# The low half of an expert's weights: one GpSimd operation or four quarters

**Profile.** How to read it: one execution, slowest core, us unless ns; L and a number is a source line. 1 busy time by engine, 2 the same in 40 slices (tenths; PEclk the granted TensorE clock), 3 DMA queues, 4 the chain that set the end, 5 groups by cost and what they waited for, 6 DMA issues and landing times. The chain is left out here.

```text
span 2580.9 us, 50111 instructions
## 1 busy us (share of the span) xinstructions
PE 2288.8 (89%) x18646; PEld 1818.6 (70%) x18646; DVE 1732.7 (67%) x3311; ACT 1450.5 (56%) x2504; POOL 1071.6 (42%) x1011
## 2 busy tenths in 40 slices
PE   3879999999999994889999999999982988888886
PEld 1446888888888872446888888888872655555554
DVE  3893667766767664892666767767662777777765
ACT  2345566666666662344666666666661655544553
POOL 0243344444545460233344544445462334344432
PEclk9999999999999997999999999999995999999998
DMA  2000000100110012000000100010023132323311
GB/s 87 28 30 9 10 18 18 34 18 18 34 34 18 18 50 75 32 31 3 10 18 18 34 18 27 26 34 18 18 69 103 40 81 88 99 81 101 99 35 21
DMA packets 87769, 103.17 MB, mean 40 GB/s; under 512 B 30733, under 2 KB 65814, under 8 KB 87532
## 3 DMA queue, kind: packets, MB, share of 16 engines
q1 hardware_dynamic: 71980, 69.66, 9.2%
q0 software_dynamic: 13376, 30.34, 4.2%
q10 hardware_dynamic: 2176, 0.01, 0.0%
HBM read 59.14 MB, written 45.21 MB: 40 GB/s over the span
## 5 line engine op out<-in xcount | busy, mean ns | idle before, releaser
L681 PE MATMUL ps<-arena 128*128 128x256 f16 (+4 forms) x3136 | 896.8, 286 | 74.8 <-DVE arena L1624 42.4
L683 PE MATMUL ps<-arena 128*128 128x256 f16 (+4 forms) x3136 | 895.8, 286 | 0.0
L682 PE MATMUL ps<-arena 128*128 128x256 f16 (+4 forms) x3136 | 895.8, 286 | 0.0
L999 POOL TENSOR_TENSOR arena<-arena 128x512 f16<-128x512 f32 x512 | 557.9, 1093 | 675.1 <-ACT arena L1041 667.8
L1030 ACT ACTIVATE arena<-ps 128x512 f32<-128x512 f32 x512 | 306.0, 598 | 506.4 <-PE ps L683 504.7
L1195 PE MATMUL ps<-arena 128*128 128x257 f16 x2048 | 560.8, 274 | 10.3 <-ACTq L711 10.3
L1197 PE MATMUL ps<-arena 128*128 128x257 f16 x2048 | 557.8, 272 | 0.0
L1196 PE MATMUL ps<-arena 128*128 128x256 f16 x2048 | 557.3, 272 | 0.0
L1092 DVE TENSOR_TENSOR arena<-ps,arena 128x512 f32<-128x512 f32 x480 | 330.6, 689 | 328.7 <-ACT arena L1030 326.8
L681 PEld LDWEIGHTS ps<-arena 128*128 128x128 f16 (+1 forms) x3136 | 308.7, 98 | 178.8 <-issue 55.7
L1035 ACT ACTIVATE arena<-arena,score 128x512 f32<-128x512 f32 x512 | 365.5, 714 | 1.5 <-DVE arena L1080 1.3
(11 more groups left out here) (239 smaller groups left out, 2619.2 us busy)
## 6 DMA issues: line engine op xcount, KB each, us to landing
token_rows<-arena SPq DMA_DIRECT2D x16, 1026.0 KB
arena<-in_L_ffn_w SPq DMA_DIRECT2D x16, 1024.0 KB, 13.7
arena<-in_xT SPq DMA_DIRECT2D x16, 512.0 KB, 4.0
residual_rows<-arena SPq DMA_DIRECT2D x16, 512.0 KB, 2.9
arena<-residual_rows SPq DMA_DIRECT2D x16, 512.0 KB, 4.4
out_tokens<-arena SPq DMA_DIRECT2D x16, 512.0 KB
arena<-token_rows,arena POOLq DMA_INDIRECT x88, 4.0
out_tokens<-arena POOLq DMA_INDIRECT x88
```

The costliest lines, as they stand in the source:

```text
L681: nc.tensor.matmul(out, x_hi, y_hi, start=start and i == 0, stop=False)
L682: nc.tensor.matmul(out, x_hi, y_lo, start=False, stop=False)
L683: last = nc.tensor.matmul(out, x_lo, y_hi, start=False, stop=stop and i == len(parts) - 1)
L999: pool.tensor_tensor(g.pl[:, v % RING], kept(v), g.ph[:, v % RING], ALU.subtract).then_inc(s.p_lo2, 1)
```

**Timings so far.**

| | before |
|---|---|
| time, median of 3 | 2581.79 us |
| the profiled execution, time | 2582.72 us |
| its span | 2580.9 us |
| TensorE matmul busy | 2288.8 us, 89% |
| VectorE busy | 1732.7 us, 67% |
| ScalarE busy | 1450.5 us, 56% |
| GpSimd busy | 1071.6 us, 42% |
| mean granted TensorE clock | 0.957 of full |

**Task.**

```python
buf = jnp.zeros((E, C, D)).at[idx, pos_safe].set(x, mode='drop')   # E = 8 experts, D = 256, C = 1281 tokens each
hmid = jax.nn.relu(jnp.einsum('ecd,edf->ecf', buf, w1) + b1[:, None, :])   # F = 1024
ybuf = jnp.einsum('ecf,efd->ecd', hmid, w2) + b2[:, None, :]
y_tok = ybuf[idx, pos_g] * (prb * kept)[:, None]
```

**Change tried.** The subtraction that makes a low half is issued as four subtractions, each over 512 of the 2048 elements of every partition: for `w1` half of one of its two planes, for `w2` two of its eight. Only the last one raises `w_low`. The values are the same.

```diff
                 raw, hi, lo = ((g.w1_raw, g.w1_hi, g.w1_lo), (g.w2_raw, g.w2_hi, g.w2_lo))[which]
-                pool.tensor_tensor(lo[:, half], raw[:], hi[:, half], ALU.subtract).then_inc(s.w_low, 1)
+                for c in range(4):
+                    if which == 0:
+                        at = (slice(None), c // 2, slice(c % 2 * F // 2, (c % 2 + 1) * F // 2))
+                    else:
+                        at = (slice(None), slice(c * FC // 4, (c + 1) * FC // 4))
+                    part = pool.tensor_tensor(lo[:, half][at], raw[at], hi[:, half][at], ALU.subtract)
+                part.then_inc(s.w_low, 1)
```

**Outcome.** The edit cost 1.2% of the run time.

| | before | after |
|---|---|---|
| time, median | 2583.73 us | 2615.36 us (2611.36 to 2619.89) |
| ratio of the times | | 1.0123, 95% interval 1.0098 to 1.0147 |
| span of the profiled execution | 2580.9 us | 2613.3 us |
| mean granted TensorE clock | 0.957 | 0.948 |

What follows compares the result with a forecast made beforehand. The GpSimd chain of low halves and scatters was taken to bound TensorE in the expert stage. With every passage 4 + 14 - 10 = +8 us, with none +4; +4 was taken: 2586 us, range 2575 to 2599.

Steps and rivals of the forecast that it cites:

- TensorE is bound by the GpSimd chain there: Expert stage: TensorE cannot begin the next expert before GpSimd's second low half; it waited 16.0 us over six.
- a stall saved inside it is lost again at its end: First low half: the 2.63 us stop of TensorE, if avoided, returns at the wait for the second half.
- the engines exclude each other both ways: Low halves: if so, VectorE's operations of 0.56 and 1.2 us enter between GpSimd's quarters.
- up to three passages: First low half: VectorE operations entering between quarters, about 2 us each expert, 14 us for seven.
- 0.28 us more for each half: Each of 14 low halves: four quarters take 4.36 us against 4.08, together 4 us.
- 18 us forecast: GpSimd chain of the low halves: 4 us for longer quarters and 14 us for VectorE's passages.
- an earlier y_done: After the second half: GpSimd's 2.65 us wait shrinks, next weights load up to 2.4 us earlier for each expert.
- 10 us of gain: TensorE's share of the earlier next weights, perhaps 10 us in all, out of VectorE's 25.2 us wait.
- The price of -10: The same gain from earlier next weights, entered as -10 us in the sum.
- +8 us: Expert stage, VectorE passing at every boundary: 4 + 14 - 10 = +8 us.
- +4 as the likeliest: Expert stage: the change taken as the forecast, +4 us, also the sum if VectorE passes at no boundary.

**Why the prediction was wrong.**

**Where the 32 us are.** The main cause is that VectorE's operations enter between the quarters of the first half and lengthen a chain on GpSimd (first half, three scatters, second half) that TensorE waits for before each new expert. The chain grew from 12.79 to 15.84 us in the mean, 21.4 us for seven experts. With the first half alone in quarters the kernel took 2618.27 us, with the second alone 2585.16, against 2583.04 before: the first half has the whole loss. The second half adds next to nothing because VectorE, though its subtraction waited beside all seven of them in that run, was let in at none of their boundaries. And with both halves in quarters and the scatters taken out of the chain the kernel took 2591.78 us.

TensorE's waits of over 0.45 us in the expert stage, summed by their place:

| what TensorE waits for, us | before | after |
|---|---|---|
| VectorE, held by the first half | 17.1 | 0 |
| the second half, before a new expert | 18.1 | 60.9 |
| where VectorE takes the next weights' largest value | 21.4 | 4.6 |
| the scales, which need GpSimd's reduction | 8.9 | 29.9 |

**That TensorE is bound by the GpSimd chain there, and that a stall saved inside it is lost again at its end:** right. The first row went to nothing, and the second grew by 42.8 us: 21.4 of chain, and the rest is TensorE coming earlier.

**That the engines exclude each other both ways, so that up to three passages cost about 2 us for each first half, beside 0.28 us more for each half:** right in kind and near in size, 18 us forecast and 21.4 measured. A first half grew by 1.99 us. A second half grew by 0.40, not 0.28. And a term was missing: the scatters behind the first half took 0.66 us more for each expert. Before, VectorE's wide operations cost them little (1.30, 1.32 and 0.97 us in one preparation); after, in the second of seven, the first scatter took 1.97 us beside a wide operation that had got in ahead of it, and the next 1.82 us beside the copy that used to run only behind the second half.

VectorE's subtraction, 0.56 us alone, took 3.87 us beside a whole half, and a quarter took 2.13 us when a VectorE operation of 1.2 us went first. The Trainium skill (SBUF — State Buffer, section "SBUF: two separate sides") says that whichever starts first of a VectorE operation with two SBUF inputs and a GpSimd operation that reads SBUF holds a shared pair of ports for the whole instruction, and the other one is blocked. This trace agrees.

The scatter of 1.97 us stood beside line 1612, an addition of 128x1024 float32 with both inputs in SBUF; with that operation cut to 16 columns it took 1.20 us. The Trainium skill (SBUF — State Buffer, section "Who interferes with whom") infers that such a VectorE operation does not hold up the descriptors that GpSimd writes. In this case the measured scatter speaks against it, unless it was held in reading its row numbers, which the trace does not separate.

**That an earlier y_done (VectorE's signal that a group's rows are finished, which GpSimd awaits before it gathers and scatters) would bring the next weights earlier and give TensorE some 10 us:** this is the step that failed. The first part happened. GpSimd no longer waits for y_done after the second half (2.65 us before, 0.16 after), VectorE's wait for the weights fell from 25.2 to 1.0 us, and TensorE's waits at that place (third row) from 21.4 to 4.6. But none of it was kept. The next thing VectorE needs is the reduction over the partitions, which GpSimd issues behind four gathers, four scatters and about 6 us in which it shows no work. Ahead of those gathers GpSimd stood idle until the y_done of the new expert's first group, in the mean 8.5 us before and 12.4 after: what it had gained went into this wait. In the six cycles that the trace holds from end to end the reduction came 38.4 us after the end of the second half before, and 39.3 us after. TensorE, which got there sooner, waited for it 29.9 us instead of 8.9. The 10 us of gain are a loss of 4 when both places are taken together (-16.8 + 21.0). The price of -10 was read from one wait, without asking what would end the next one.

**What is left of the loss.** From one end of a second half to the next a cycle took 73.67 us before and 78.51 after. Of the 4.84 us, 2.96 are the chain, 0.88 lie between its end and the reduction, and 1.00 between the reduction and the next first half. The last two make 11 us for six cycles. In both, more of the time that hangs on TensorE passed at the half clock. The time from the end of the chain to the gathers behind the y_done of the new expert's first group was 21.6 us in the mean before, 1.7 us of it at the half clock, and 22.7 us after, 4.4 us of it at the half clock. The kernel before alone shows the same: its three cycles without half clock there took 20.6 to 20.9 us, its three with 3.4 us of it 22.2 to 23.0. Between the reduction and the next first half the clock was at half for 1.1 us in the mean before and for 5.1 after. By slices of a microsecond (the stretch and its length; busy share and instructions of TensorE, its weight loads, VectorE, ScalarE and GpSimd; the granted clock; DMA), around the start of an expert before:

```profile
2272.00:2273.00 1.00, 0.29 (x1) 0.13 (x2) 1.00 (x2) 0.00 (x0) 0.58 (x1) 0.86 0.00 0
...
2275.00:2276.00 1.00, 1.00 (x7) 0.72 (x5) 0.01 (x1) 0.90 (x2) 0.78 (x1) 0.50 0.00 0
2276.00:2277.00 1.00, 1.00 (x8) 0.44 (x7) 0.56 (x1) 0.22 (x1) 0.70 (x2) 0.93 0.08 25
```

and after, where TensorE restarted at 2291.26 behind 7.31 us of idling:

```profile
2288.00:2289.00 1.00, 0.00 (x0) 0.00 (x0) 1.00 (x1) 0.00 (x0) 1.00 (x2) 1.00 0.00 0
2289.00:2290.00 1.00, 0.00 (x0) 0.00 (x0) 1.00 (x1) 0.00 (x0) 1.00 (x2) 0.63 0.21 2
...
2295.00:2296.00 1.00, 1.00 (x6) 0.28 (x5) 0.36 (x1) 0.00 (x0) 0.75 (x1) 0.50 0.72 213
2296.00:2297.00 1.00, 1.00 (x7) 0.46 (x6) 0.00 (x0) 0.00 (x0) 0.70 (x2) 0.95 0.66 185
```

It is at half speed (1.2 of 2.4 GHz) for some 3.4 us behind the restart in the kernel before, and for some 4.8 us in the kernel after. At the reduction the difference is sharper. TensorE had waited there 1.68 us in the kernel before (the first fence) and 4.09 us in the kernel after (the second):

```profile
2315.00:2316.00 1.00, 1.00 (x12) 0.90 (x10) 0.73 (x2) 0.90 (x3) 0.00 (x0) 1.00 0.00 0
```

```profile
2335.00:2336.00 1.00, 1.00 (x6) 0.74 (x5) 0.72 (x2) 0.90 (x3) 0.00 (x0) 0.50 0.00 0
...
2340.00:2341.00 1.00, 1.00 (x7) 0.56 (x6) 0.51 (x1) 0.92 (x2) 0.00 (x0) 0.77 0.00 0
```

Both kernels show what follows: where TensorE waited 4.1 us or more for the reduction, the next first half started 23.3 to 24.3 us after the reduction had, one case of the kernel before among them; where it waited up to 2.1 us, 21.9 to 22.7 us after. So these 11 us are tied to the longer waits by the trace; that they are the clock's doing was not tried by a run that changes nothing else. The pair of runs with three wide VectorE operations cut to 16 columns, so that they could hardly lengthen the first half, points the same way: with quarters 2607.43 us, with whole halves 2581.75. The chains differed by only 1.61 us for each expert there, 11 us in all, and the reduction was waited for 30.2 us against 11.6 (waits over 0.45 us), so that more than half of the 26 us lies outside the chain.

**The number itself:** the case that came was the one in which VectorE enters at nearly every boundary of the first half, 18 of 21. The forecast gave it +8 us and took +4 as the likeliest; without the 10 us of gain, and with 3 us more of chain, it would have been some 21 us. The other 11 are the two stretches around the reduction, in which the forecast had seen no loss.

**What to carry to other kernels.**

Cutting an operation on one of two engines that exclude each other can let the other one in, and that is a price as well as a gain: ask whose time stands on the path that ends last, and add the length of every operation that can enter at each boundary to that engine's chain. A stall saved in front of a wait that another engine sets only makes that wait longer, and so does a load that arrives earlier when the next step needs the same busy engine; follow the gain to the next two waits before counting it.

**What the runs showed of the hardware that was not expected.**

VectorE does not always get in at a boundary. In three of the seven second halves of the changed kernel its subtraction was waiting from before the first quarter and was let in only after the fourth:

```profile
2286.02 5.55 DVE L1630 TENSOR_TENSOR arena<-arena 128x385 f16<-128x385 f32 x1 [0.19 <-issue]
2286.66 4.48 POOL L1487 TENSOR_TENSOR arena<-arena 128x512 f16<-128x512 f32 x4
```

In the first halves it got in at every boundary at which it was waiting. With the second half alone in quarters it waited beside all seven second halves and got in at none, not even where it had come during the first quarter. It is not the layout of the second half: with the scatters issued behind both halves, so that its quarters stood directly behind those of the first half, VectorE got in there too. What the second halves that were not entered share is that their first quarter started 0.02 us or less behind a scatter, while a first half starts behind 7 to 8 us of idling: at 29 boundaries of such second halves VectorE was waiting and was not let in once. Why a scatter just ahead does this is open.

A quarter alone costs 1.15 us and starts 1.12 us after the one before it, so four take 4.48 us against 4.08 for one operation: 0.13 us for each cut. And the granted clock of TensorE can fall to half while it still stands idle: it was at 1.00 for the first microseconds of the 7.31 us wait and at 0.50 before TensorE had started again.
